# GIN layers whose rows are written before their normalisation, in a graph network kernel on one core

**Profile.** The page is one execution under the profiler, slowest core; times in us unless marked ns, Lnnn a source line. Parts: engine busy times, 40 slices in busy tenths (PEclk is TensorE's granted clock), DMA queues, the critical chain, the costliest instruction groups (busy, mean ns, idle before and its releaser), DMA issues. The chain is left out here.

```text
span 11370.7 us, 220928 instructions
## 1 busy us (share of the span) xinstructions
PE 8596.1 (76%) x45810; PEld 6076.7 (53%) x45810; DVE 7286.3 (64%) x23151; ACT 4938.4 (43%) x13139; POOL 4712.5 (41%) x4733
## 2 busy tenths in 40 slices
PE   6999959977657768767777785489844898448986
PEld 1344537765546657655557774365433654336544
DVE  7999974445685565577887686575345753457545
ACT  0366605541284464554562373144421444214446
POOL 0377715537637527347337535710047100471002
PEclk9999959998789999999998796589855898558985
DMA  0000001226666686788762275565565655656555
GB/s 6 2 3 3 3 12 63 66 64 196 203 228 192 211 280 205 234 272 256 232 209 92 85 264 189 154 206 172 187 189 153 206 172 189 187 153 207 171 170 198
DMA packets 994205, 1786.43 MB, mean 157 GB/s; under 512 B 181326, under 2 KB 184468, under 8 KB 993596
## 3 DMA queue, kind: packets, MB, share of 16 engines
q1 hardware_dynamic: 855868, 1548.00, 40.8%
q0 software_dynamic: 137984, 234.70, 8.3%
HBM read 1033.88 MB, written 748.13 MB: 157 GB/s over the span
## 5 line engine op out<-in xcount | busy, mean ns | idle before, releaser
L746 POOL DMA_INDIRECT rows<-h,idx x1568 | 1527.1, 974 | 928.5 <-issue 472.6
L831 DVE TENSOR_TENSOR acc<-acc,part 128x128 f32 (+1 forms) x3136 | 943.4, 301 | 868.9 <-PE part L872 268.8
L872 PE MATMUL part<-equal,relu 128*128 128x128 f32 x2352 | 607.2, 440 | 940.3 <-DVE acc L831 478.6
L1556 PE MATMUL spread<-z,select 128*128 128x128 f32 x6272 | 909.3, 291 | 305.1 <-issue 167.8
L872 PEld LDWEIGHTS part<-equal,relu 128*128 128x128 f32 x2352 | 523.9, 328 | 1023.7 <-DVE acc L831 620.0
L1556 PEld LDWEIGHTS spread<-z,select 128*128 128x128 f32 x6272 | 803.3, 201 | 390.7 <-issue 223.6
L1581 POOL TENSOR_TENSOR inverse<-spread,minus_half 128x4 f32<-128x4 f32 x392 | 488.8, 1247 | 1038.4 <-DVE spread L1594 1038.4
L1781 POOL MEMSET power<- 128x2 f32 (+1 forms) x6 | 0.6, 99 | 2127.9 <-POOLq L1817 1107.3
L763 ACT ACTIVATE relu<-plus 128x512 f32<-128x512 f32 x294 | 185.1, 630 | 1317.6 <-DVE plus L808 1317.6
L872 PE MATMUL part<-equal,rows 128*128 128x128 f32 x3136 | 490.7, 306 | 326.4 <-issue 119.3
L1930 ACT ACTIVATE wide_sb<-wide,affine 128x512 f32<-128x512 f32 x588 | 456.1, 777 | 574.6 <-PE wide L1953 518.5
(11 more groups left out here) (341 smaller groups left out, 22528.7 us busy)
## 6 DMA issues: line engine op xcount, KB each, us to landing
near<-sum_r SPq DMA_DIRECT2D x686, 256.0 KB, 4.2
sum_r<-acc SPq DMA_DIRECT2D x392, 256.0 KB
own<-self_q SPq DMA_DIRECT2D x294, 256.0 KB
sum_r<-sum_sb SPq DMA_DIRECT2D x294, 256.0 KB
plus<-groups SPq DMA_DIRECT2D x294, 256.0 KB, 2.8
h_in<-h SPq DMA_DIRECT2D x294, 256.0 KB
groups<-u_t SPq DMA_DIRECT2D x294, 256.0 KB
z_t<-groups SPq DMA_DIRECT2D x294, 256.0 KB
```

Source lines behind the costliest of these rows:

```text
L746: nc.gpsimd.indirect_dma_start(rows[:, ring, j, :], None, table, bass.IndirectOffsetOnAxis(ap=idx[:, ring, j:j + 1], axis=0)).then_inc(cam ...
L831: nc.vector.tensor_tensor(to, to, of, ALU.add).then_inc(gathered, 1)
L872: last = nc.tensor.matmul(part_ps[par][0][:, j * P:(j + 1) * P], source_rows[:, held, j, :], equal[:, par, j, :], start=True, stop=True)
L1556: t = nc.tensor.matmul(spread_ps[par][:, j * P:(j + 1) * P], select[:, par, j, :], z[:, par, j, :], start=True, stop=True)
```

**Starting point.**

| phase | from, us | to, us | PE, DVE, ACT, POOL busy in a stretch of 100 us inside it | PE clock there |
|---|---|---|---|---|
| norm_rows, first | 3072 | 3416 | 55.92, 88.84, 87.13, 40.13 | 0.88 |
| norm_rows, second | 5492 | 5941 | 80.80, 87.06, 69.39, 30.53 | 1.00 |
| segment_sum of L2 | 5941 | 6540 | 78.96, 69.76, 30.02, 65.28 | 0.80 |
| norm_rows, third | 6540 | 6935 | 87.94, 87.30, 79.51, 34.78 | 1.00 |
| GIN layer 1: segment_sum | 8349 | 8878 | 41.21, 56.43, 14.26, 75.92 | 0.50 |
| gin_in | 8878 | 9222 | 100.00, 78.49, 59.41, 0.00 | 1.00 |
| gin_middle | 9222 | 9569 | 100.00, 37.38, 45.42, 0.00 | 1.00 |
| gin_out | 9569 | 9764 | 57.40, 35.96, 41.90, 0.00 | 0.50 |
| final_rows | 10987 | 11371 | 68.97, 56.66, 61.22, 26.17 | 0.50 |

**Reference program.**

```python
h = x @ W_atom + b_atom
ea = edge_attr @ W_bond + b_bond
for i in range(3):
    agg = segment_sum(relu(h[src] + ea), dst)
    z = ((1.0 + eps[i]) * h + agg) @ W1[i] + b1[i]
    z = relu(batch_norm(z, g1[i], be1[i])) @ W2[i] + b2[i]
    h = relu(batch_norm(z, gn[i], bet[i]))
return h @ W_out + b_out
```

**Modification.**

`gin_out` goes. In layers 0 and 1 `gin_middle` itself turns its product into rows, not yet normalised, and stores rows and columns. `segment_sum` of the GIN turns every gathered tile into columns, where ScalarE normalises it (in layer 0 it only copies), VectorE adds the bonds, which are now kept as columns, and TensorE turns the sum back: eight more transposes in each group, with a longer pipeline. In layers 1 and 2 `gin_next` stands in for `gin_in`: it reads columns, normalises them on ScalarE, and gets the spread sums as columns by exchanging the operands of that matmul, so that its own turn goes. Beside it, `norm_rows` copies its level tiles on GpSimd (before: ScalarE in the first, VectorE in the second and third), the weighted `segment_sum` of L2 has its sums zeroed by ScalarE in place of VectorE, and `final_rows` runs its stages in another order, the output one step later.

```diff
-            stages = [(front, 5)] if added is not None or messages is not None else []
+            stages = [(front, 8 if added is not None else 5)] if added is not None or messages is not None else []
...
-                wait(pool, both if added is not None else summed, g - SPAN + 1, passed)
+                wait(pool, in_turned if added is not None else summed, g - SPAN + 1, passed)
...
+            if norm is not None:
+                pool_norm(pool)
...
+            def mid_part(i, g, slot):
+                par = slot % 2
+                wait(act, in_turned, g + 1)
+                wait(act, both, g - 1)
+                if norm is None:
+                    nc.scalar.copy(mid[:, par, :], in_ps[par][:, :]).then_inc(mid_made, 1)
+                else:
+                    nc.scalar.activation(mid[:, par, :], in_ps[par][:, :], ACT.Relu, bias=affine[:, 0, 1:2],
+                                         scale=affine[:, 0, 0:1]).then_inc(mid_made, 1)
...
             def relu_part(i, g, slot):
-                wait(act, both, g + 1)
+                wait(act, backed, g + 1)
                 wait(act, summed, g - 1)
-                nc.scalar.activation(relu[:, slot % 2, :, :].rearrange("p j d -> p (j d)"), plus[:, slot % SPAN, :], ACT.Relu).then_inc(ready, 1)
+                nc.scalar.activation(relu[:, slot % 2, :, :].rearrange("p j d -> p (j d)"), back_ps[slot % 2][:, :], ACT.Relu).then_inc(ready, 1)
...
+            def clear(i, g, slot):
+                span, at = divmod(slot, SPAN)
+                wait(act, turned, g + 1)
+                wait(act, carried, 1)
+                nc.scalar.copy(acc[:, span, :, at * W:(at + 1) * W], zeros[:, :].unsqueeze(1).to_broadcast([P, 2, W])).then_inc(cleared, 1)
...
-            stages = [(relu_part, 2)] if added is not None else []
-            stages += [(scale, late - 1)] if weight is not None else []
+            if norm is not None:
+                act.wait_ge(affine_in, 1)
+            stages = [(relu_part, 1), (mid_part, 5)] if added is not None else []
+            stages += [(scale, late - 1), (clear, late - 2)] if weight is not None else []
             stages += [(take, late if weight is None else late - 2)] if not plain else []
             if table is not None:
-                stages += [(stage, 5)]
+                stages += [(stage, 5 if added is None else 12)]
...
             def add(i, g, slot):
                 ring = slot % SPAN
-                wait(v, came[ring], 16 * J * (2 * i + slot // SPAN + 1))
+                wait(v, mid_made, g + 1)
                 wait(v, plussed[ring], 16 * (2 * i + slot // SPAN + 1))
-                nc.vector.tensor_tensor(plus[:, ring, :], plus[:, ring, :], rows[:, ring, :, :].rearrange("p j d -> p (j d)"),
-                                        ALU.add).then_inc(both, 1)
+                nc.vector.tensor_tensor(plus[:, ring, :], plus[:, ring, :], mid[:, slot % 2, :], ALU.add).then_inc(both, 1)
...
-            stages += [(add, 2)] if added is not None else []
-            paced(v, *stages, (clear, late - 2), *[(part(v), lead) for part, lead in other["v"]], ring=BODY)
+            stages += [(add, 4)] if added is not None else []
+            stages += [(clear, late - 2)] if weight is None else []
+            paced(v, *stages, *[(part(v), lead) for part, lead in other["v"]], ring=BODY)
...
+            def turn_in(i, g, slot):
+                par, ring = slot % 2, slot % SPAN
+                wait(pe, came[ring], 16 * J * (2 * i + slot // SPAN + 1))
+                wait(pe, mid_made, g - 1)
+                for j in range(J):
+                    last = nc.tensor.transpose(in_ps[par][:, j * P:(j + 1) * P], rows[:, ring, j, :], k["ident"][:, :])
+                last.then_inc(in_turned, 1)
+
+            def turn_out(i, g, slot):
+                par, ring = slot % 2, slot % SPAN
+                wait(pe, both, g + 1)
+                wait(pe, ready, g - 1)
+                for j in range(J):
+                    last = nc.tensor.transpose(back_ps[par][:, j * P:(j + 1) * P], plus[:, ring, j * P:(j + 1) * P], k["ident"][:, :])
+                last.then_inc(backed, 1)
...
-            stages = [(sum_part, 0)]
+            stages = [(turn_out, 2)] if added is not None else []
+            stages += [(sum_part, 0)]
+            stages += [(turn_in, 6)] if added is not None else []
...
-                nc.tensor.matmul(out_ps[par][:, :], k["one_rows"][:, :], m["bond_b"][:, :], start=True, stop=False)
-                for j in range(J):
-                    t = nc.tensor.matmul(out_ps[par][:, j * P:(j + 1) * P], rows_t[:, par, j * P:(j + 1) * P], m["bond"][:, :],
-                                         start=False, stop=j == J - 1)
-                t.then_inc(made, 1)
+                nc.tensor.matmul(out_ps[par][:, :], m["bond"][:, :], rows_t[:, par, :], start=True, stop=True).then_inc(made, 1)
...
-                t = nc.tensor.matmul(spread_ps[par][:, j * P:(j + 1) * P], select[:, par, j, :], z[:, par, j, :], start=True, stop=True)
+                of, by = (z, select) if turned_out else (select, z)
+                t = nc.tensor.matmul(spread_ps[par][:, j * P:(j + 1) * P], of[:, par, j, :], by[:, par, j, :], start=True, stop=True)
...
-            paced(pool, (pool_part(pool), 0), ring=RING)
+            paced(pool, level_in(pool, mybir.EngineType.Pool, nc.gpsimd.tensor_copy, z_passed), (pool_part(pool), 0), ring=RING)
...
-            paced(v, *([level_in(v, mybir.EngineType.DVE, nc.vector.tensor_copy)] if second is not None else []), (total, 0), choose_in(v), (move(v), -1), ring=RING)
+            paced(v, (total, 0), choose_in(v), (move(v), -1), ring=RING)
...
-            paced(act, *([level_in(act, mybir.EngineType.Activation, nc.scalar.copy)] if second is None else []), down_in(act), (norm_out, -1), *([(out_down, -2), (second_out, -3)] if second is not None else []), ring=RING)
+            paced(act, down_in(act), (norm_out, -1), *([(out_down, -2), (second_out, -3)] if second is not None else []), ring=RING)
...
+def gin_next(nc, k, m, layer, affine, y_cols, sums, z_cols, stats):
...
+            def front(i, g, slot):
...
+                sp.dma_start(y_in[:, slot, :], block_of(y_cols, g)).then_inc(came[slot], 16)
...
+        @block.scalar
+        def _(act):
+            def hidden(i, g, slot):
+                wait(act, came[slot], 16 * (i + 1))
+                wait(act, u_made, g - 1)
+                nc.scalar.activation(h_t[:, slot % 2, :], y_in[:, slot, :], ACT.Relu, bias=affine[:, 0, 1:2],
+                                     scale=affine[:, 0, 0:1]).then_inc(h_made, 1)
+            paced(act, level_in(act, mybir.EngineType.Activation, nc.scalar.copy), (hidden, 2), down_in(act), ring=RING)
...
+            def front(i, g, slot):
+                par = slot % 2
+                wait(v, h_made, g + 1)
+                wait(v, spreads, g + 1)
+                wait(v, wide, 2 * (g - RING + 1))
+                wait(v, stored[slot], 16 * i)
+                nc.vector.scalar_tensor_tensor(u_t[:, slot, :], h_t[:, par, :], m["eps_row"][:, layer:layer + 1], spread_ps[par][:, :],
...
+            paced(v, (front, 1), choose_in(v), (back, 0), ring=RING)
...
+        def _(pe):
+            def back(i, g, slot):
+                wait(pe, u_made, g + 1)
+                wait(pe, counted, 2 * (g - 1))
+                for h in range(2):
+                    nc.tensor.matmul(wide_ps[slot % 2][h][:, :], m["gin1"][:, layer, h * P:(h + 1) * P], u_t[:, slot, :],
+                                     start=True, stop=True).then_inc(wide, 1)
+            paced(pe, (back, 0), spread_in(pe), turn_in(pe), ring=RING)
...
+def gin_middle(nc, k, m, layer, z_cols, stats, y_cols, stats2, y_rows=None):
...
+            def rows_out(i, g, slot):
+                wait(sp, rows_down, g + 1, passed_sp)
+                sp.dma_start(rows_of(y_rows, g), y_sb[:, slot, :]).then_inc(rows_stored[slot], 16)
+            paced(sp, *([(rows_out, -4)] if y_rows is not None else []), (back, -1), (front, 3), ring=RING)
...
+            def rows_part(i, g, slot):
+                wait(act, backed, g + 1)
+                wait(act, rows_stored[slot], 16 * i)
+                nc.scalar.copy(y_sb[:, slot, :], back_ps[slot % 2][:, :]).then_inc(rows_down, 1)
+            paced(act, (hidden, 0), *([(rows_part, -3)] if y_rows is not None else []), ring=RING)
...
-def gin_out(nc, k, m, layer, y_cols, stats2, h_rows):
...
-            def norm(i, g, slot):
-                wait(act, came[slot], 16 * (i + 1))
-                wait(act, turned, g - 1)
-                nc.scalar.activation(h_t[:, slot % 2, :], y_t[:, slot, :], ACT.Relu, bias=affine[:, 0, 1:2],
-                                     scale=affine[:, 0, 0:1]).then_inc(normed, 1)
...
+
+            def turn(i, g, slot):
+                wait(pe, y_down, g + 1)
+                wait(pe, rows_down, g - 1)
+                for j in range(J):
```

(150 more changed lines are left out.)

59 lines of the change are left out of this document (4 added, 55 removed).

**Outcome.** New time over old: 0.9435, so faster.

The changed kernel takes 10736.97 us (median of 4, 10713.74 to 10751.4) against 11385.31 us before (4 runs): ratio 0.9435, 95% interval 0.9422 to 0.9448. The profiled span went from 11370.7 to 10732.1 us.

What follows compares the result with a forecast made beforehand. The prediction saw no engine bounding the whole program, each phase having its own limit (gathers, TensorE or a ring of waits). Its terms were summed to -502 us and it forecast 10910 us, range 10810 to 11080.

Steps and rivals of the forecast that it cites:

- the row phase: The separate row phase, run twice at 195 us each, goes away: -390 us.
- the middle phase of two layers: Middle phase takes four transposes in each of 98 groups, 59 us a layer, on TensorE, which sets the pace: +118 us.
- the W1 phase of two layers: The phase multiplying by W1 loses as many transposes, -118 us, but VectorE's 78% leaves less: counted as -85 us.
- three segment sums: GIN segment sums: the longer pipeline drains about six steps more, some 16 us each, and normalisation delays two starts: +60 us.
- the gathers hide the new turns: GIN segment sum: gathers keep the pace at 5.0 us a group; eight transposes add 2.4 us of TensorE to about 2.1.
- turns at full clock: Middle and W1 phases: a transpose costs 0.15 us on TensorE at full clock.
- reordered, about 3.2 us a group: Closing phase: a new order takes it from 3.9 to about 3.2 us a group, -65 us.
- a ring of waits: Closing phase: no engine is over 69% busy, so waits in a ring set its 3.9 us a group.
- until TensorE limits: Three norm phases: level copies leave VectorE or ScalarE, both 80 to 87% busy, until TensorE sets the limit: -110 us.
- leaves VectorE at 70%: L2's segment sum: the clearing of its sums leaves VectorE, which is 70% busy: -30 us.
- The route to a slower end: GIN segment sums: the new chain doesn't overlap, 7 us a group instead of 5, +590 us, about 11480 us; slower had 0.05.

**Why the direction was right and the size too small.**

The kernel became 648 us faster, for two causes of nearly the same weight. The rework of GIN took away two runs of the row phase, 393 us together, and with what it costs elsewhere it is worth 309 us by phases; with every side part put back, the kernel took 11059 us against 11377 before, 317 us less. The three side parts (level copies on GpSimd, the zeroing in L2 on ScalarE, the new order of the closing phase) brought 329 us by phases, and putting them back cost 322.

The forecast had GIN right: the row phase -390 (measured -393), the middle phase of two layers +118 (+87), the W1 phase of two layers -85 (-85), three segment sums +60 (+82); net -297, measured -309. It had the side parts too small: -205 for -329. That is 124 of the 171 us by which the gain exceeded the forecast; 12 came from GIN, and 25 from the forecast itself: its terms add up to -502, while 10910 us is only 477 below the time before, a difference that no term accounts for. The last 10 lie outside the phases compared here.

- **Right: the gathers hide the new turns.** The forecast let GpSimd's gathers go on setting the pace of the segment sum. They do: in layer 1 first to last gather took 504 us before and 514 after, 5.1 and 5.2 us a group, and TensorE was busy 57% of the time, 3.0 us of a group where the forecast allowed 4.5. The sum of layer 1 grew by 31 us, two thirds of it at its ends, as forecast: the last gather came 26 us ahead of the W1 phase's first addition before and 41 us after, and the first gather came 5 us after the phase's start, behind the normalisation. The other 10 us are the slower gathers, which had been put at nothing.
- **Right, with a size off: turns at full clock.** The forecast took 0.15 us for a transpose, the busy time of one in the W1 phase. In the middle phase, with TensorE busy all the time in both kernels, the 392 added to a layer cost 43.6 us, 0.11 us each, although the trace records 0.15 us of busy time for these too (117.7 us in 784). Busy time is not what the phase grows by.
- **Hit by luck: the W1 phase.** The forecast counted -118 and cut it to -85, because VectorE, 78% busy, would leave less; no row gave the size of the cut. VectorE did not become the limit: it rose to 88% with TensorE still busy 100%. Put down to the 784 transposes that went, the gain is 0.11 us each, as in the middle phase; so a price that was too high and a discount that did not come cancelled.
- **Wrong: the three side parts**, in three terms:
  - **The closing phase, forecast -65, measured -123.** The step that failed is "reordered, about 3.2 us a group". The forecast named a ring of waits, engines that each stand waiting for the next, as what set 3.9 us a group, but not what would be the limit without it; 3.2 was not worked out from any row. The busy shares before give a lower floor: 69% of TensorE and 61% of ScalarE in 3.9 us are 2.7 and 2.4 us. The phase came to 260.4/98 = 2.66 us, with the DMA queues 94% busy at 310 GB/s; what limits it there stays open. Two edits were needed. With ScalarE's order alone put back, all of it returned (386 us): ahead of normalising group g ScalarE had to put out group g-3, and VectorE makes that group's shift only behind the sum of group g-2, which needs the product of g-2, and that its normalised tile. So the ring closed over two groups. With the store's issue alone put back by one step the phase took 310 us: the queue that also issues loads stood waiting for an output of the same step (69.4 us in 180, against 44.5), and ScalarE's wait for its loaded tile rose from 18 us in 190 to 48 us in 220. VectorE's exchange of stages did nothing, for shift(g-2) ahead of sum(g) and shift(g-1) behind it are the same sequence.
  - **The norm phases, forecast -110, measured -147.** The limit was named rightly, "until TensorE limits", but the size was not worked out from it. TensorE's 81 and 88% of 448 and 395 us are 362 and 348 us, which alone would be -134; the second and third phase came to 361 and 339 us, with TensorE at 97%. These are the two that took the copies off VectorE, and they gained 87.5 and 56.3 us. In them those copies had been 124.4 us of VectorE's busy time, with 45.9 us of idle time ahead of them that was put down to issue, where the code loads their offsets. With copies of that size added to VectorE again, without the offsets, the phases gave back 45 and 23 us, about half; the cause of the other half stays open. The first norm phase took its copies off ScalarE, 87% busy, and gained 3.5 us: VectorE at 89% went on as before. Of two engines nearly alike in busy share, only one set the pace.
  - **Zeroing in L2, forecast -30, measured -58.** The step that failed is "leaves VectorE at 70%", the share taken as a sign of little weight. A memset of 0.91 us in each of 98 groups is 89 us; taking it off VectorE brought 58 us, and adding such a memset to VectorE again cost 46 (587 us in place of 541). It had stood in a chain from VectorE's shares over ScalarE to TensorE's next turn. Without it the phase went to its next limit, the gathers: 81 in 100 us, where 70 had been issued before. The Trainium skill, Perfetto Trace Analysis, section "Identifying the Most-Contended Engine", would have the most occupied engine worked on first, with TensorE judged by the arithmetic that it does or by its weight loads, not by its busy matmuls. The trace does not bear that order out here: TensorE was the fullest by matmuls (79%) and by weight loads (76%) alike, and relief on VectorE at 70% shortened the phase by a tenth.
- The route to a slower end, a GIN step of 7 us for want of overlap, did not come: 76 gathers in 100 us are 5.3 us a group, and over the whole of layer 1 it was 514/98 = 5.2 us.

**What to carry to other kernels.**

Where no engine is full, write out the ring of waits with its length in groups, and then work out the floor without it from each engine's busy time in that phase, the gathers included; a size between the two is a guess. An engine that works in order can pay for an instruction's time in each step at 70% busy, if the instructions behind it are waited for (0.91 us a group off VectorE brought 0.6 us a group in L2), and gains next to nothing at 87% where another engine sets the pace (ScalarE in the first norm phase, 3.5 of 344 us). When a pipeline is reordered, look at the DMA queue's own order too: a store that waited for the current step held up the loads behind it, 50 us in 98 groups.

**What the runs showed of the hardware.**

- The granted clock of the GIN segment sum rose from 0.50, the lower level of 1.2 GHz, to 0.65 to 0.79 on average over windows of 100 us, part of the time at the upper of 2.4 GHz, as eight transposes a group took TensorE's busy share from 41 to 57%. The phase, which goes by its gathers, did not become shorter for it. The same busy share does not always come with a higher clock: `gin_out` before had TensorE 57% busy, with transposes alone, and stayed at 0.50; why the two differ stays open. The closing phase ran at 0.50 to 0.55 before and at 0.67 to 0.69 after.
- The closing phase and the second and third norm phase came to 286 to 320 GB/s with the DMA share at 0.87 to 0.95. The Trainium skill, DMA: Bandwidth & Descriptors, section "Specifications", gives about 358 GB/s as the limit of memory for one core, half of a stack's; no run here passed 336 GB/s in a window of 100 us.
